# Two of the three v_back copies issued one step later, behind the second scores

## The edit

The two copies that read only the pair itself leave the end of its step. They are issued by SyncE in the next step, once the second scores of that pair are done (`scores_ready` at 2n + 2), ahead of the wait for the store of x1. The third copy, which reads the pair in front, stays where all three were, with a semaphore of its own. ScalarE now waits for this one alone before it overwrites the `v` of the pair in front; `times_v` waits for all three as before.

```diff
@@ semaphores
         v_back_in = [sem(f"v_back_in{i}") for i in range(2)]
+        v_last_in = [sem(f"v_last_in{i}") for i in range(2)]
@@ SyncE, step(s)
                     load_w_qkv((s.layer + 1) % DEPTH, 0, 2 * INNER, wqk_in)
+                if runs(back1):
+
+                    sp.wait_ge(scores_ready, 2 * back1.n + 2)
+                    src, dst, done = v[back1.par], v_back[back1.par], v_back_in[back1.par]
+                    sp.dma_start(dst[WINDOW:P, :, :], src[0:P - WINDOW, :, :]).then_inc(done, 16)
+                    sp.dma_start(dst[0:WINDOW, 1, :], src[P - WINDOW:P, 0, :]).then_inc(done, 16)
                 if runs(back2):
                     sp.wait_ge(d_free, ring_d.at(s, "y")[1] + 1)
...
                     sp.wait_ge(a_free, ring_a.at(s, (1, "v", 1))[1] + 1)
-                    q = WINDOW
-                    src, old, dst = v[now.par], v[1 - now.par], v_back[now.par]
-                    done = v_back_in[now.par]
-                    sp.dma_start(dst[q:P, :, :], src[0:P - q, :, :]).then_inc(done, 16)
-                    sp.dma_start(dst[0:q, 1, :], src[P - q:P, 0, :]).then_inc(done, 16)
-                    sp.dma_start(dst[0:q, 0, :], old[P - q:P, 1, :]).then_inc(done, 16)
+                    sp.dma_start(v_back[now.par][0:WINDOW, 0, :], v[1 - now.par][P - WINDOW:P, 1, :]).then_inc(
+                        v_last_in[now.par], 16)
@@ TensorE, times_v
                 if half == 0:
-                    pe.wait_ge(v_back_in[pair.par], 48 * (pair.k + 1))
+                    pe.wait_ge(v_last_in[pair.par], 16 * (pair.k + 1))
+                    pe.wait_ge(v_back_in[pair.par], 32 * (pair.k + 1))
@@ ScalarE, copy_v
                 if i == 8 and later(now.n):
 
-                    act.wait_ge(v_back_in[1 - now.par], 48 * (prev(s).pair(0).k + 1))
+                    act.wait_ge(v_last_in[1 - now.par], 16 * (prev(s).pair(0).k + 1))
```

## The computation

```python
def local_attention(q, k, v):
    b, h, n, d = q.shape
    w = WINDOW
    nw = n // w
    bq = q.reshape(b, h, nw, w, d)
    bk = k.reshape(b, h, nw, w, d)
    bv = v.reshape(b, h, nw, w, d)
    def look(t):
        p = jnp.pad(t, ((0, 0), (0, 0), (1, 0), (0, 0), (0, 0)))
        return jnp.concatenate([p[:, :, :nw], p[:, :, 1:]], axis=3)
    bk2, bv2 = (look(bk), look(bv))
...
    sim = jnp.einsum('bhwie,bhwje->bhwij', bq, bk2) * QK_SCALE
    sim = jnp.where(mask, -jnp.finfo(sim.dtype).max, sim)
    attn = jax.nn.softmax(sim, -1)
    out = jnp.einsum('bhwij,bhwje->bhwie', attn, bv2)
    return out.reshape(b, h, n, d)
```

## Baseline

| what | value |
|---|---|
| measured runs | 4634.17 us median of 3 (4632.89 to 4639.07) |
| profiled execution | 4644.36 us; span of its profile 4642.6 us |
| TensorE busy, matmuls (PE) | 4130.6 us, 89% |
| TensorE weight loads (PEld, overlap PE) | 2769.5 us, 60% |
| VectorE (DVE) busy | 2893.4 us, 62% |
| ScalarE (ACT) busy | 2615.3 us, 56% |
| GpSimd (POOL) busy | 2707.4 us, 58% |
| DMA | 208.29 MB, of which 198.51 MB in the queue of the kernel's own transfers |
| granted TensorE clock, mean | 0.95 |

### Its profile

The page is one execution under the profiler, slowest core; times in us unless marked ns, Lnnn a source line. Parts: engine busy times, 40 slices in busy tenths (PEclk is TensorE's granted clock), DMA queues, the critical chain, the costliest instruction groups (busy, mean ns, idle before and its releaser), DMA issues. The chain is left out here.

```text
span 4642.6 us, 152879 instructions
## 1 busy us (share of the span) xinstructions
PE 4130.6 (89%) x66876; PEld 2769.5 (60%) x66876; DVE 2893.4 (62%) x4211; ACT 2615.3 (56%) x4412; POOL 2707.4 (58%) x3440
## 2 busy tenths in 40 slices
PE   5879788679999999999999999999999999999994
PEld 2434344346666666666666666666666666666663
DVE  5565656456666666666666656666666666666664
ACT  2545353445555556666666655555656556666662
POOL 0000000067777777778777867677767777777781
PEclk9989898889999999999999999999999999999997
DMA  0000000111111211112211212111221112221122
GB/s 28 3 16 2 15 2 16 38 42 46 44 47 46 67 51 46 47 46 71 58 49 48 57 51 56 45 46 46 61 55 46 46 46 55 57 62 50 47 59 79
DMA packets 246285, 208.29 MB, mean 45 GB/s; under 512 B 118461, under 2 KB 227224, under 8 KB 235256
## 3 DMA queue, kind: packets, MB, share of 16 engines
q1 hardware_dynamic: 245624, 198.51, 16.3%
HBM read 68.01 MB, written 29.77 MB: 21 GB/s over the span
## 5 line engine op out<-in xcount | busy, mean ns | idle before, releaser
L782 DVE TENSOR_TENSOR products<-bank_d,table 128x1024 f32<-128x1024 f32 x768 | 933.1, 1215 | 861.8 <-ACT sq L609 840.9
L905 POOL TENSOR_TENSOR products<-products 128x2048 f32<-128x2048 f32 x192 | 871.8, 4541 | 458.4 <-DVE products L782 458.4
L410 PE MATMUL bank_d<-w_qkv,xT 128*128 128x512 f32 x1536 | 830.8, 656 | 14.4 <-issue 5.8
L609 ACT ACTIVATE sq<-bank_d 128x512 f32<-128x512 f32 x768 | 465.5, 606 | 449.9 <-PE bank_d L410 437.8
L942 POOL TENSOR_TENSOR qk_rot<-products,rnorm 128x2048 f32<-128x2048 f32 x192 | 695.7, 3624 | 7.6
L780 DVE TENSOR_REDUCE ss<-sq 128x16 f32<-128x1024 f32 x384 | 465.6, 1213 | 123.3 <-ACT sq L609 123.0
L869 POOL MEMSET ident<- 128x128 f32 x1 | 0.2, 205 | 911.0 <-POOLq L1060 911.0
L949 POOL TENSOR_TENSOR prob<-prob,inv_sum 128x1024 f32<-128x1024 f32 x192 | 365.4, 1903 | 250.7 <-DVE inv_sum L762 250.7
L1487 DVE TENSOR_REDUCE part_max<-s_max 128x1 f32<-128x512 f32 (+3 forms) x768 | 398.6, 554 | 150.7 <-PE s_max L1236 101.9
L440 PE MATMUL bank_a<-probT,v 64*64 64x32 f32 x12288 | 397.1, 222 | 60.4 <-issue 60.4
L656 ACT ACTIVATE attnT<-bank_a 128x512 f32<-128x512 f32 x384 | 208.4, 594 | 428.1 <-PE bank_a L440 428.1
(11 more groups left out here) (166 smaller groups left out, 7220.4 us busy)
## 6 DMA issues: line engine op xcount, KB each, us to landing
v_back<-v SPq DMA_DIRECT2D x96, 768.0 KB, 5.4
v_back<-v SPq DMA_DIRECT2D x192, 128.0 KB, 5.4
xs<-x_layers SPq DMA_DIRECT2D x194, 64.0 KB, 2.1
xr<-x_layers SPq DMA_DIRECT2D x96, 128.0 KB, 2.7
x<-x SPq DMA_DIRECT2D x96, 128.0 KB, 1.8
xs<-x SPq DMA_DIRECT2D x192, 64.0 KB
x_layers<-x SPq DMA_DIRECT2D x96, 128.0 KB, 1.8
w_qkv<-in_Wqkv_dram SPq DMA_DIRECT2D x7, 1024.0 KB, 5.1
```

The source lines that it names most:

```text
L410: nc.tensor.matmul(bank[:, :], xT[:, P * a:P * (a + 1)], w_qkv[:, col:col + 512], start=True, stop=True).then_inc(d_filled if i < 8 else a ...
L609: nc.scalar.activation(sq[j % 2][:, 8 * c:8 * c + 8, :], bank_d[slot][:, :].rearrange("p (h d) -> p h d", d=DH), ACT.Square).then_inc(squa ...
L782: nc.vector.tensor_tensor(products[:, a, head:head + 8, :, :].rearrange("p h r (o d) -> p h r o d", o=2), bank[:, :].rearrange("p (h r d) ...
L905: link(nc.gpsimd.tensor_tensor(products[:, a, :, 0, :], products[:, a, :, 0, :], products[:, a, :, 1, :], ALU.add))
```

## Timing with the edit

The kernel now needs 3.4% less time.

The changed kernel takes 4477.33 us (median; 4464.64 to 4480.6 in 4 runs) against 4633.64 us of the kernel before (4 runs): ratio 0.9655, 95% interval 0.9634 to 0.9676.

A forecast was written before the change was run, and what follows sets the result against it. The prediction took TensorE to bound the kernel: 4634 less 96 us of issue stops and 16 us of clock dips gives 4522, raised to 4540 us for waits behind the scores; range 4480 to 4610, faster 0.85.

The forecast's parts named there:

- TensorE bounds the kernel here: Where the change acts: TensorE is busy 36 us of a 38.5 us step, and the other engines mostly wait for it.
- Its instructions come late: At the products with v and v_back: TensorE's 1.52 and 1.70 us stops on "issue" are late instruction packets during the copies.
- At the new place a late packet can hide, and no new wait for data is due: Behind the second scores: some 120 TensorE instructions until 3024 us; copies start 13 us ahead of their products, landing took 5.4.
- 96 of the 110.7 us of stops will go: At the two product rows: issue time of 110.7 us goes, except 15 us kept for the 128 KB copy that stays.
- the clock term: After stops: half the granted-clock dips go, 1.7 us for one step in five, 0.5 x 1.7 x 19, about 16 us.
- The 18 us set aside for new waits behind the scores: Behind the scores: some of the gain turns up as waits for ScalarE and VectorE, so 4540 us instead of 4522.
- The strongest way to the other side: Behind the scores: copies delay packets as before, 1.7 us stop in each of 96 steps, 4686 us; slower given 0.07.

## Looking back

### Why the forecast was right in direction and too small

**The main cause.** TensorE gets its instructions in packets of 16 KB, one for 256 instructions, and while the copies from `v` to `v_back` run such a packet starts late: some 3 us after TensorE has entered the block before, against a median of 0.87 us in the changed kernel. Moving the copies away from the products took away stops in which the next block had not come, 110.7 to 29.9 us of issue time, and with them the half clock behind the stops, 73.2 us of TensorE's busy time. With 896 KB of copies from DRAM to DRAM put back at the old place, which touch no tile of the kernel, the time was 4637.25 us, 1.0013 of before: the load on the DMA engines at that place is the whole of it. The copies put back touch none of the kernel's tiles, and TensorE's instructions were those of the changed kernel. That the packets stand in line behind the copies in the DMA engines is inferred from this; no trace shows the line itself. That the stops are missing instruction blocks is read from their places: 64 of 64 in the kernel before, 19 of 19 in the changed one and 73 of 73 in that run stand at the same place modulo 256 and end 1.2 to 1.8 us behind the landing of such a packet. With five instructions added to each step of the kernel before, which makes it 5 x 256, and the copies left alone, the stops gathered within ten instructions of one place, in 93 steps, and the time went up to 1.0269 of before. With the same padding and another offset they gathered at another place and the time was 1.0176 of before; that run was meant to be rid of them, and its offset was off by some 40 instructions.

**"TensorE bounds the kernel here" was right.** A step without a stop takes 35.2 us in most cases in both kernels, of which TensorE is busy for 34 (583.16 of 600 us from 2000 to 2600 us of the kernel before), and a stop is not made good later: with one made by hand in each step the span grew by 255 us, for 139 us of stops more and 117 us of busy time.

**"Its instructions come late" was right**, read from two stops that no tile and no engine explains and from 8.73 MB in 533 packets. The Trainium skill, "Runtime: NRT & Kernel Launch", section "Instruction fetch mechanics", says that instruction memory is refilled in 16 KiB blocks of 256 instructions through a DMA queue of the sequencer's own; by its 16384 B packets, one each 256.0 instructions, the trace agrees. The same section of the Trainium skill calls the cost of crossing a block "mostly hidden". Here that holds for the steps without a stop alone: 59 of 95 steps of the kernel before had one, 64 stops of 113.8 us in all.

**"At the new place a late packet can hide, and no new wait for data is due" was right.** For blocks entered within 1 us of the large copy's first packet, the next packet starts some 3 to 4 us after in either kernel, but at the new place the next block is reached 12 to 13 us after, not 5 to 6. The waits of TensorE name no DMA at the products of the changed kernel. The place is not a narrow one: with the copies issued behind the first scores, so that they run under the dense second scores, the kernel took 4480.45 us, which is the same.

**"96 of the 110.7 us of stops will go" was nearly right.** 80.8 us went. The 29.9 us that are left are not mainly from the 128 KB copy that stayed: with 256 KB left there they were 35.9 us. Of the 19 stops that are left nine stand at the end of the first half of the products, at 220 to 252 instructions, where the kernel before has nine as well. Their packets start 1.5 to 3.8 us after the block before is entered, though the DMA engines are busy for only 0.15 to 0.27 of that time; what makes those late is open. Six stand in the second half, with the DMA engines busy for 0.55 to 0.89 of it.

**The step that failed is the clock term, the time given back by stops that no longer bring the lower clock: 16 us, measured 73.** The mechanism was named, its size was not measured: it was taken as one dip of 1.7 us in every fifth step, and half of them due to stops. In the trace 37 of the 59 steps with a stop hold a stretch at the lower clock, 2 of the 36 without, and a step with a stop has 2.95 us at the lower clock on average, one without 0.47. Over the layers the time at the lower clock fell from 265 to 119 us; at half speed that is worth 73 us, and the busy time fell by 73.2. A stop made by hand in each of the 96 steps of the changed kernel, with the DMA engines all but idle, shows the same thing alone: for 139 us of stops more it cost 255 us, 117 of them in the same matmuls running slower. So a us of stop at this place cost 0.8 to 0.9 us again in clock (117.4 / 139; 73.2 / 80.8). The Trainium skill, "TensorE: Matmul & The Clock Gate", Part 1, says that the array's clock is one of two, 1.2 or 2.4 GHz, by how busy TensorE was of late; the trace agrees, with windows at 1.00 ahead of the stop and 0.50 behind it.

**The 18 us set aside for new waits behind the scores were wrong.** Steps without a stop mostly took 35.2 us before and after, so none can be seen. Since the kernel before ran at that pace for 600 us on end, its own trace held the floor, and the pace of its undisturbed stretch would have told the most that could be gained without any term for the clock: 59 steps x (38.8 - 35.2) is about 212 us to be had, of which the change got 167 between the first step's products and the last's.

**The strongest way to the other side, the copies doing the same harm at the new place,** did not come: the changed kernel has three stops of over 0.9 us at the scores and one just behind, 6 us together, where 163 us were feared.

### What to carry to other kernels

When a bound TensorE stops on "issue" under heavy transfers, number its instructions: stops at one place modulo 256, each ending a little over a microsecond behind an instruction packet, are most likely missing code, and here they were mostly cured by moving the large transfer to a stretch where TensorE takes few instructions in a microsecond, not by touching the data. Look for a stretch of the same trace where the same step runs without stops; its time for a step is the floor, clock and all, and the distance to it is the most that can be gained (here about 212 us, of which 167 came). With unrolled steps whose count of instructions is near a multiple of 256, any edit of that count moves the harm to other steps, so compare kernels with the same stream, as the run with the copies from DRAM to DRAM did.

### What the hardware showed that was not expected

- A step's count of TensorE instructions matters by itself: 1275 gave stops in 59 of 95 steps, 1280 with the edges at a bad place gave stops in 93, and 4754.22 us against 4627.7 us with the same work and the same transfers.
- A stop of 1.90 us was followed by more than 6 us at half the clock, in which four matmuls of the projections took 3.78 us in place of 1.98.
- Copies of 896 KB from DRAM to DRAM brought as much stopping as copies of the same shape from SBUF to SBUF: 118.7 and 110.7 us of issue time at the products.
- An instruction packet can start late with the DMA engines lightly loaded: at 26 stops under the scores, of 1.1 us mostly, it started some 4.4 us after the block before was entered, with the engines busy for about 0.1 of that time.
